# First attention of a fused four-block kernel: bulk weights behind the queries' way over DRAM, and work placed into waits

## The chip, the cores and the metric

One Trainium2 chip, eight cores, one program on all of them. Each pair of cores has one of the four batch items and each core writes half of its tokens. The metric is the device time of the slowest core in microseconds (us); lower is better. Engines are named as the profile names them: PE (matmul) with PEld (its weight loads), DVE, ACT, POOL, SP (which here only issues DMAs).

## The reference, cut to what matters

Four blocks with residuals; every block starts with a layer norm.

```python
x = x + xattn0(layernorm(x), ctx)      # 32 query heads of 8, 8 key groups, S = 256, D = 256, causal, bias b_o
x = x + ffn0(layernorm(x))             # three "bitlinear" products, hidden 704: activations rounded to 8 bit,
                                       # weights to -1/0/1:  clip(round(w / mean|w|), -1, 1) * mean|w|
x = x + xattn1(layernorm(x), ctx)      # 16 heads of 128, 4 key groups, rms norms, rope, ctx keys first
x = x + ffn1(layernorm(x))             # top-2 of 8 experts, low-rank updates (A, B) of base matrices, hidden 896
```

## The kernel before, in words

`build` runs four stages, each an `nc.Block()` in which every engine has its own instruction stream; a block ends when all engines have ended. The engines meet only at semaphores (`wait_ge`). The order of the work is written out by hand.

`first_attention` (L239 to L748) is where most of the change is. Queries, keys and running maxima are split into bf16 parts and stacked on 99 rows, so that one bf16 matmul gives an almost exact fp32 score. The eight key groups g = 0..7 go through a software pipeline of ten steps s = 0..9 on PE: maxima of group s, scores of s-2, turned maxima of s-1 (`turn_maxima`, whose result DVE copies into `Qt` in `rows`), product with the values of s-3, turn of the output of s-4 (`turn`), which DVE divides (`attended`). `turn(k)` waits until `attended(k-1)` has freed its bank.

Groups 0 to 3 get their query rows by matmuls with a pick matrix (`stack_queries`, then ACT or DVE out of PSUM). Groups 4 to 7 get theirs by DMA: POOL writes the three bf16 parts of the upper query half to DRAM (`parked`, L340) and, once these have landed, reads them back into `Qt` in stacked form by three DMAs (L350). PE waits for them ahead of step 4 (`p.loaded["queries"]`).

SP's queue issues nearly all weights in one go at the start (L282 to L298): the small ones for this stage, then WVC, WKC, w12, w3, WK, WV, WQ, tables, WO, WA, WG, 12.4 MB in all. The later stages' fp32 weights are split in place into two bf16 halves on POOL (`split_in_place`, L901), which counts them in `p.split_done`; consumers wait for the count of the weight they use (`p.HAVE`).

The tail of `first_attention`: DVE adds up |w| of the first feed-forward's weights together with ACT, PE sums over partitions (L733), DVE forms the inverse means (`weight_scales`, L519), POOL multiplies and rounds the weights (L367, L370), then splits WQ; DVE clips them (L546 to L558). The output projection's first half (L742, L743) stands between `turn(6)` and `turn(7)`, the second is L748.

`first_ffn` starts on PE with the context's values (`context_value`, L916) and keys (`context_keys`, L929) of the *second* attention, ahead of its own transposes (L859). In `second_attention` POOL ends with the splits of WO, WA, WG, WB, WD, WDA, WDB. `second_ffn` has nothing on POOL; PE starts with matmuls that keep it busy (L85) around the small matmuls of the norm and of the router (L1596 to L1606), and then L1615.

## Time and profile before

| | us |
|---|---|
| median of 3 runs | 246.04 (245.47 to 246.38) |
| the profiled execution, its own time | 246.01 |
| its span on the slowest core (6) | 244.2 |
| spans of cores 0 to 7 | 244.0, 242.3, 237.1, 243.9, 238.0, 240.8, 244.2, 241.9 |
| blocks on core 6 | first attention 0 to 89.4, first ffn to 113.4, second attention to 190.7, second ffn to 244.2 |
| busy on core 6 | PE 188.5, DVE 142.8, POOL 112.4, ACT 96.7 |

A span is from a core's first to its last instruction; the device time is 1.8 us more than the span of the slowest core. The clock column of a stretch is the TensorE clock granted, as a share of full speed: 1.00 is 2.4 GHz, 0.50 is 1.2 GHz. All rows are of core 6.

### The profile page before, as it was taken

How to read it: one execution, taken by the hardware profiler on the slowest of the kernel's cores; microseconds unless marked ns; L12 is line 12 of the kernel's file. 1: busy time of each engine (PE TensorE's matmuls, PEld its weight loads, DVE VectorE, ACT ScalarE, POOL GpSimd, SP SyncE). 2: the span in 40 equal slices, each digit the busy share in tenths (PEclk: the TensorE clock that was granted, in tenths of full speed). 3: DMA queues.
4: the chain of work that ended last, by engine and by line, in shares of the span. 5: the costliest groups of instructions: out<-in, count | busy, mean ns of one | idle time of the engine just before them, and what ended most of it. 6: DMA issues, size and time to landing. Idle time of an engine off the chain costs nothing. (4 is left out here: it accounts for less than half of the span.)

```text
span 244.2 us, 4003 instructions; the slowest of 8 cores (237.1 to 244.2 us)
## 1 busy us (share of the span) xinstructions
PE 188.5 (77%) x1543; PEld 134.6 (55%) x1552; DVE 142.8 (58%) x315; ACT 96.7 (40%) x198; POOL 112.4 (46%) x136
## 2 busy tenths in 40 slices
PE   7249677049679729886899989999960799999995
PEld 2128453016445316533778457677850498988882
DVE  4692873027657555397598768757620356277564
ACT  2013479007437304605354846665430326432221
POOL 8971429800029943003006999999999100000000
PEclk9957997759999968799999999999995569999999
DMA  5999999910000000001999700000000000000000
GB/s 117 255 319 345 294 293 313 286 57 3 0 1 3 0 0 0 3 0 26 270 299 306 242 1 0 3 0 3 1 3 0 0 0 3 0 3 1 3 0 21
DMA packets 12328, 21.20 MB, mean 87 GB/s; under 512 B 2308, under 2 KB 8070, under 8 KB 12054
## 3 DMA queue, kind: packets, MB, share of 16 engines
q1 hardware_dynamic: 10374, 19.48, 25.9%
q0 software_dynamic: 1008, 0.69, 1.3%
q10 hardware_dynamic: 928, 0.79, 1.2%
q8 instruction: 12, 0.20, 0.3%
q14 instruction: 6, 0.05, 0.1%
HBM read 20.72 MB, written 0.33 MB: 86 GB/s over the span
## 5 line engine op out<-in xcount | busy, mean ns | idle before, releaser
L501 DVE TENSOR_REDUCE NM<-pair 128x2 bf16<-128x512 f32 (+1 forms) x24 | 15.9, 687 | 21.5 <-PE pair L641 13.5
L901 POOL TENSOR_TENSOR kv_room<-kv_room 128x512 bf16<-128x512 f32 x6 | 6.6, 1118 | 36.7 <-SPq L1027 17.0
L442 ACT ACTIVATE PT<-pair 128x512 f32<-128x512 f32 x24 | 12.8, 600 | 21.4 <-PE pair L665 21.1
L1666 PE MATMUL d<-zm,WB 128*128 128x256 bf16 x168 | 19.3, 273 | 0.3 <-DVE zm L1542 0.3
L1666 PEld LDWEIGHTS d<-zm,WB 128*128 128x128 bf16 x168 | 16.3, 98 | 2.3 <-issue 0.5
L367 POOL TENSOR_SCALAR raw<-raw,inv 128x704 f32<-128x704 f32 x4 | 3.3, 845 | 23.9 <-DVE inv L519 23.9
L901 POOL TENSOR_TENSOR WB<-WB 128x448 bf16<-128x448 f32 x16 | 14.3, 936 | 0.0
L1090 ACT ACTIVATE E<-c,bias,rq 128x512 f32<-128x512 f32 x16 | 12.3, 774 | 4.9 <-DVE bias L1177 4.9
L1186 DVE TENSOR_TENSOR ropeT<-c,ropeT 128x512 bf16<-128x512 f32 x16 | 10.7, 685 | 5.6 <-ACT ropeT L1098 5.6
L1329 PE MATMUL c<-kv_room,ropeT 128*128 128x128 bf16 x192 | 13.0, 218 | 1.3 <-DVE ropeT L1186 1.2
L1329 PEld LDWEIGHTS c<-kv_room,ropeT 128*128 128x128 bf16 x192 | 11.7, 96 | 2.8 <-DVE ropeT L1186 1.8
L1098 ACT ACTIVATE ropeT<-c 128x512 bf16<-128x512 f32 x16 | 9.2, 599 | 9.4 <-PE c L1316 9.4
L1304 PE MATMUL c<-kv_room,QT 128*128 128x512 bf16 x44 | 12.1, 388 | 0.4
L79 ACT ACT_TABLE_LOAD x8 | 10.3, 1283 | 3.5 <-issue 3.4
L639 PE MATMUL pair<-tri,identb 128*128 128x512 bf16 x8 | 3.3, 408 | 10.7 <-DMA Qt<-parked_q 10.3
L1172 DVE TENSOR_REDUCE nm<-c 128x1 f32<-128x512 f32 x16 | 10.5, 680 | 0.1
L1681 PE MATMUL d<-WQ,WDA 128*128 128x256 bf16 x84 | 10.3, 272 | 0.0
L901 POOL TENSOR_TENSOR WQ<-WQ 128x512 bf16<-128x512 f32 x8 | 9.7, 1250 | 0.0
L1316 PE MATMUL c<-identf,E 128*128 128x128 f32 x64 | 9.1, 273 | 0.0
L1681 PEld LDWEIGHTS d<-WQ,WDA 128*128 128x128 bf16 x84 | 8.2, 98 | 1.0
L85 PE MATMUL pair<-warm 128*128 128x512 bf16 x25 | 7.5, 463 | 1.3 <-POOL warm L302 1.3
L664 PE MATMUL pair<-Qt,Km 99*128 99x512 bf16 x16 | 6.3, 412 | 2.8 <-ACT PT L442 2.8
(303 smaller groups left out, 494.6 us busy)
## 6 DMA issues: line engine op xcount, KB each, us to landing
WB<-WB_in SPq DMA_DIRECT2D x1, 3584.0 KB, 17.2
WQ<-WQ_in SPq DMA_DIRECT2D x1, 2048.0 KB, 17.2
WO<-WO_in SPq DMA_DIRECT2D x1, 2048.0 KB, 22.9
WG<-WG_in SPq DMA_DIRECT2D x1, 1792.0 KB, 18.7
WDA<-WDA_in SPq DMA_DIRECT2D x1, 1792.0 KB, 24.6
raw<-w12T_in SPq DMA_DIRECT2D x1, 1408.0 KB, 14.2
WA<-WA_in SPq DMA_DIRECT2D x1, 1024.0 KB, 26.4
WD<-WD_in SPq DMA_DIRECT2D x1, 896.0 KB, 19.9
```

What stands on the lines that cost most here:

```text
L79: act.activation(p.idle[:, :], p.eps[:, 0:1], function)
L442: act.activation(exps(g)[:, i, :], bank[i][:, :], ACT.Exp).then_inc(s_e, 1)
L501: v.tensor_reduce(out, src, AX.X, ALU.max, negate=True).then_inc(s_fa, 1)
L901: return g.tensor_tensor(half(words, 1), words_f32(words), half(words, 0), ALU.subtract)
L1090: act.activation(E[:, u % 2, h, :], Sb(h)[:, :], ACT.Exp, bias=bias[:, u % 2, h:h + 1], scale=rq[:, 1, REP1 * u + h:REP1 * u + h + 1], acc ...
L1098: act.activation(PTs[:, i % 4, 0, :], turned(u, k)[:, :], ACT.Copy).then_inc(s_phi, 1)
L1172: ch.add(v.tensor_reduce(nm[:, u % 2, h:h + 1], Sb(h)[:, :], AX.X, ALU.max, negate=True))
L1186: v.tensor_tensor(PTs[:, i % 4, 1, :], turned(u, k)[:, :], PTs[:, i % 4, 0, :], ALU.subtract).then_inc(s_plo, 1)
L1304: pe.matmul(Sb(h)[:, :], half(QT[:, REP1 * u + h, :, :], x), half(p.KT[:, u, :, :], y), start=(i == 0), stop=False)
L1329: mm = pe.matmul(bank[6][:, h * P:(h + 1) * P], PTs[:, i % 4, x, h * P:(h + 1) * P], half(p.V[:, k, u * HD1:(u + 1) * HD1, :], y), start=( ...
L1666: mm = pe.matmul(lora(m, w), half(p.WB[:, w, t, m * P:(m + 1) * P, :], x), zm[:, y, w, t, :], start=(i == 0), stop=(i == 3 * ET1 - 1))
L1681: mm = pe.matmul(ranks(t), half(p.WDA[:, m, t * P:(t + 1) * P, :], x), HW[:, y, m, :], start=(m == 0 and i == 0), stop=(m == MT1 - 1 and i ...
```

## The change

- SP: x first, then wk, the masks, wv; then SP waits until wq has landed, issues w12 and w3, waits for the query parts, issues the three writes to DRAM, waits for them, issues the three reads, and only then WVC, WKC, WQ, WK, WV, wo, tables, WO, WA, WG. The six DMAs of the queries leave POOL's queue; wo leaves ACT's.
- The constant rows 96 to 98 of `Qt` for groups 4 to 7 come from one ACT instruction ahead of the norm's square root, instead of POOL's memset and addition (L332, L335). POOL now builds the context parts after the last query part, splits WVC, WKC, WQ, then rounds, then splits WK, WV. `pick` and `pickw` for the second ffn are built on POOL at the end of `second_attention`.
- Start on PE: 17 warming matmuls instead of 12, 2 more ahead of the query projection; the stacks of keys 1 and queries 1 move behind the first maxima; keys 1 use bank 1. ACT loads the table for Exp right after the second query part.
- Pipeline: on PE `turn` stands ahead of `turn_maxima`, `product` last; on DVE `attended` and `weight_scales` stand behind the first of the three maxima of a step. The sums of |w|: DVE takes the second half of w12 (s = 1, 2), ACT keeps the first.
- Tail: the first half of the output projection comes in step 9; ten of the twelve `context_value` matmuls stand between the turns ahead of the last output half, the last two behind it. Rounding and clipping of W3 move into `first_ffn` on DVE, between `diagonals` and the silu products.
- POOL splits WDA and WDB (9 pieces) in `second_ffn`; PE waits for them ahead of the last product. WK and WV are counted as 4 pieces each.

```diff
-PIECES = {"WQ": 8, "WO": 8, "WA": 4, "WG": 7}
+PIECES = {"WQ": 8, "WK": 4, "WV": 4, "WO": 8, "WA": 4, "WG": 7}
+SPLIT_ORDER = "WVC WKC WQ WK WV WO WA WG".split()
+IN_ATTENTION = 20
@@ sync
-                load_weights(p, sp, "WVC WKC")
+                sp.wait_ge(s_wq, 16)
                 sp.dma_start(p.w12, ...)
                 sp.dma_start(p.w3, ...)
-                load_weights(p, sp, "WK WV WQ")
+                for x, (sem, n) in enumerate(((s_qhi, 2), (s_qp, 5), (s_qp, 6))):
+                    sp.wait_ge(sem, n)
+                    sp.dma_start(parked[x].rearrange("r j n -> j r n"), qp[:, x, 1, :]).then_inc(p.loaded["parked"], 16)
+                sp.wait_ge(p.loaded["parked"], 3 * 16)
+                for x in range(3):
+                    sp.dma_start(Qt[row:row + n, G0:2 * G0, :], ...).then_inc(p.loaded["queries"], 16)
+                load_weights(p, sp, "WVC WKC WQ WK WV")
+                sp.dma_start(wo[:, :, :], ...).then_inc(s_wo, 16)
@@ gpsimd
-                g.memset(Qt[ROW_M:ROWS, G0:2 * G0, :], 0.0).then_inc(s_fix, 1)
-                g.tensor_scalar(Qt[ROW_M:ROWS, G0:2 * G0, :], ..., cols[ROW_M:ROWS, 4:5], None, ALU.add).then_inc(s_fix, 1)
+                g.wait_ge(s_qp, 6)
                 ...
-                split_weights(p, g, "WVC WKC WK WV")
+                split_weights(p, g, "WVC WKC WQ")
                 g.wait_ge(s_inv, 1)
                 ...
-                split_weights(p, g, "WQ")
+                split_weights(p, g, "WK WV")
@@ scalar
                 bring_table(p, act, ACT.Sqrt)
+                act.wait_ge(s_cols, 16)
+                act.activation(Qt[ROW_M:ROWS, G0:2 * G0, :]..., p.warm[ROW_M:ROWS, :]..., ACT.Identity,
+                               bias=cols[ROW_M:ROWS, 4:5]).then_inc(s_fix, 1)
                 act.wait_ge(s_var, 1)
                 ...
                 query_high(1)
+                bring_table(p, act, ACT.Exp)
+                stacked("q", 1)
                 act.wait_ge(s_sk, 2)
-                masked_keys(1, bank[5]).then_inc(s_kk, 1)
+                masked_keys(1, bank[1]).then_inc(s_kk, 1)
+                stacked("q", 2)
+                stacked("q", 3)
@@ vector
+                for s in range(G0):
+                    maximum(s, 0)
+                    if s == 7:
+                        weight_scales()
+                    if s >= 5:
+                        attended(s - 5)
+                    maximum(s, 1)
+                    maximum(s, 2)
+                    ...
+                        rows(s - 1)
@@ tensor
                         maxima(s, (0, 1))
+                    if s == 0:
+                        stack("q", 1)
+                        stack_keys(1, bank[1], s_sk)
                     if s >= 2:
                         scores(s - 2)
                     if s < G0:
                         maxima(s, (2,))
                     ...
                     if s >= 4:
                         turn(s - 4)
+                    if 1 <= s <= G0:
+                        turn_maxima(s - 1)
+                    if s == G0:
+                        turn_attended(0)
+                    if s == G0 + 1:
+                        ...                       # first half of the output projection
+                    if s >= 3:
+                        product(s - 3)
                 product(G0 - 1)
                 turn(G0 - 2)
+                context_value(p, pe, 0, 0, 4)
                 turn(G0 - 1)
+                context_value(p, pe, 0, 4, 6)
+                context_value(p, pe, 1, 0, 2)
                 turn_attended(1)
+                context_value(p, pe, 1, 2, 4)
                 ...                               # second half of the output projection
+                context_value(p, pe, 1, 4, 6)
@@ first_ffn
+                v.tensor_scalar(p.W3[:, :, :], p.w3, MAGIC + 1.0, MAGIC, ALU.min, ALU.subtract).then_inc(s_w3, 1)
+                v.wait_ge(s_w3, 1)
+                v.tensor_scalar(p.W3[:, :, :], p.W3[:, :, :], -1.0, None, ALU.max).then_inc(s_w3, 1)
@@ second_attention, gpsimd
-                split_late(p, g, slice(0, None))
+                split_late(p, g, slice(0, IN_ATTENTION))
+                rank_picks(p, g, s_picks)
@@ second_ffn
+            @block.gpsimd
+            def _(g):
+                split_late(p, g, slice(IN_ATTENTION, None))
@@
                 keep_warm(p, pe, bank[2][:, :], 9)
+                pe.wait_ge(p.split_done, p.HAVE["WDB"])
```

## Rows read from the trace of the kernel before

**Rows 1.** Waits of PE: instruction, what released it, us in total, times, longest.

```profile
PE pair L639 <- DMA Qt<-parked_q: 10.3, 1, 10.3
PE d L1596 <- PEq L1027: 7.1, 1, 7.1
PE pair L664 <- ACT PT L442: 2.8, 1, 2.8
PE pair L695 <- DVE xn L512: 2.6, 2, 1.6
PE pair L733 <- DVE xn L512: 1.0, 1, 1.0
```

**Rows 2.** DMA issues: queue, count, size, median us from issue to landing.

```profile
CT<-ctxT_in ACTq DMA_DIRECT2D x1, 256.0 KB, 3.7
X<-x_in SPq DMA_DIRECT2D x1, 256.0 KB, 6.3
wq<-wq0T_in ACTq DMA_DIRECT2D x1, 256.0 KB, 6.8
parked_q<-qp POOLq DMA_DIRECT2D x3, 64.0 KB, 7.3
out<-XO SPq DMA_DIRECT2D x1, 128.0 KB, 1.7
Qt<-parked_q POOLq DMA_DIRECT2D x1, 64.0 KB, 16.1
```

**Rows 3.** Stretches: length, busy PE, PEld, DVE, ACT, POOL, clock, DMA share, GB/s.

```profile
42.30:52.40 10.10, 0.00 (x0) 0.00 (x0) 0.50 (x1) 0.37 (x1) 5.68 (x14) 0.67 0.70 216
52.40:57.80 5.40, 5.32 (x37) 2.93 (x38) 2.48 (x4) 2.70 (x6) 0.00 (x0) 0.66 0.01 3
```

**Rows 4.** Timeline of the start: start, us, engine, line, instruction.

```profile
9.18 2.29 DVE L109 TENSOR_SCALAR xn<-X,ln_mv,ln_rs 128x256 f32<-128x256 f32 x2
11.19 5.59 POOL L335 TENSOR_SCALAR Qt<-Qt,cols 3x2048 bf16<-3x2048 bf16 x1 [0.20 <-POOL Qt L332]
11.83 5.11 DVE L469 CAST kp<-kr 64x256 bf16<-64x256 f32 x1
15.48 0.38 ACT L391 ACTIVATE qp<-pair 128x256 bf16<-128x256 f32 x1 [2.23 <-PE pair L607]
17.85 1.49 PE L584 MATMUL pair<-kp,pick_words 65*99 65x256 bf16 x6 [2.40 <-DVE kp L474]
24.82 0.38 PE L639 MATMUL pair<-tri,identb 128*128 128x512 bf16 x1 [0.46 <-DVE Qt L488]
```

**Rows 5.** Timeline of PE: starts of steps 6 and 8.

```profile
62.65 0.38 PE L639 MATMUL pair<-tri,identb 128*128 128x512 bf16 x1
72.41 0.41 PE L695 MATMUL pair<-identf,OT 128*128 128x128 f32 x2 [1.55 <-DVE xn L512]
```

**Rows 6.** The page's costliest groups: the reductions of the maxima (count, busy, mean ns, idle before).

```profile
L501 DVE TENSOR_REDUCE NM<-pair 128x2 bf16<-128x512 f32 (+1 forms) x24 | 15.9, 687 | 21.5 <-PE pair L641 13.5
```

**Rows 7.** Timeline around the end of the first block and in first_ffn.

```profile
72.02 3.34 POOL L367 TENSOR_SCALAR raw<-raw,inv 128x704 f32<-128x704 f32 x4 [23.89 <-DVE inv L519]
78.68 9.72 POOL L901 TENSOR_TENSOR WQ<-WQ 128x512 bf16<-128x512 f32 x8
83.83 1.13 PE L748 MATMUL pair<-wo,wq 128*128 128x256 f32 x4 [0.47 <-ACT wq L429]
89.82 4.45 PE L916 MATMUL pair<-WVC,CTS 128*128 128x512 bf16 x11 [4.86 <-PEq L279]
82.78 1.42 DVE L546 TENSOR_SCALAR W<-raw 128x1536 bf16<-128x1536 f32 x1
```

**Rows 8.** Stretches around the end of the second attention, columns as in rows 3.

```profile
44.20:48.20 4.00, 0.00 (x0) 0.00 (x0) 0.00 (x0) 0.00 (x0) 3.78 (x13) 0.71 0.95 304
181.30:190.50 9.20, 2.04 (x12) 1.24 (x12) 0.61 (x2) 0.97 (x2) 9.07 (x10) 0.56 0.00 0
190.70:196.70 6.00, 5.65 (x18) 3.46 (x20) 2.26 (x15) 2.34 (x5) 0.00 (x0) 0.50 0.00 0
```

More of the change, by code:

```diff
@@ L269, in first_attention @@
         bank = [p.pair[i // 2][:, i % 2 * 512:(i % 2 + 1) * 512] for i in range(8)]
-        Y = lambda t: bank[(2, 5)[t]][:, 0:D]
+        Y = lambda t: bank[(5, 3)[t]][:, 0:D]
+        parts = [p.w12[:, k, m * HID0:(m + 1) * HID0] for m in range(2) for k in range(KD)]
         (s_x, s_ct, s_wk, s_wv, s_wq, s_wo, s_m, s_cols, s_eng, s_zero, s_pick, s_var, s_sd, s_xn, s_dch, s_tr, s_xT, s_v, s_va, s_k, s_khi, s_kp, s_q, s_qhi, s_qp,
@@ L851, in _ @@
             def _(pe):
-                for t in range(TB):
-                    context_value(p, pe, t)
                 for i in range(2):
```

250 lines of the change are left out of this document (113 added, 137 removed).

## The prediction, made before the change was run

> **What bounds the kernel now.** I read the spans of the cores first, then the waits of PE, then the timeline around each long wait. The kernel is a chain of four blocks, and PE is busy 188.5 us of 244.2, so what counts is where PE stands still with nothing due elsewhere. Three places stand out [rows 1]. Ahead of step 4 of the first attention PE waits 10.3 us for the upper queries to come back from DRAM. Ahead of `first_ffn` it waits 4.86 us [rows 7], and ahead of `second_ffn` 7.1 us, for a block to end. In the two block ends the late engine is POOL: the WQ split runs from 78.68 to 88.40 while PE's last matmul ends at 84.96 [rows 7], and POOL is busy 9.07 us in 181.3 to 190.5 with PE at 2.04 [rows 8].
>
> The query wait is a DMA wait in a full queue: the two-way trip costs 7.3 us (median of three writes) and up to 16.1 us for the last read, while a 128 KB store at the idle end lands in 1.7 us and a 256 KB load at the start in 3.7 us [rows 2]. In the wait itself the DMA engines run at 0.70 share and 216 GB/s with weights that nobody needs yet [rows 3]. The reader should also see that a wait costs more than its length: in the 5.4 us after it the clock is 0.66 with PE busy 5.32 us, and in the first 6 us of `second_ffn` it is 0.50, the lower level of 1.2 GHz [rows 3, 8].
>
> **The start.** Now the first maxima begin at 24.82 [rows 4]. Two terms are nearly certain. POOL's addition on the constant rows runs 11.19 to 16.78 and DVE's small cast beside it takes 5.11 us; that makes PE wait 2.40 us for the key parts [rows 4]. With the addition gone from POOL this goes. Two of the four stacks ahead of the maxima move behind them: one at the half-clock price of 1.49 us per six matmuls, one at about half of it, 2.2 together. That is 4.6. Then x stands first in SP's queue: it lands 6.3 us after issue now, CT of the same size 3.7 [rows 2], at most 2.6 gained. xn took 2.29 us beside POOL's memset; without it I estimate 0.8, so 1.5. Against this the new ACT instruction stands ahead of the square root: 2048 columns, where 256 columns take 0.38 us [rows 4], so between 0.4 and 3.0 us; I take 2.1. It also waits for `cols`, queued behind wq. Sum 4.6 + 2.6 + 1.5 - 2.1 = **6.6** (4 to 8.7, where 4 has the instruction wait for wq's present 6.8 us). The 7 added warming matmuls fit into waits for x and for xT; if they did not, they would cost up to 1.5. First maxima: 18.2.
>
> **The queries.** Step 4 was due 17.5 us after the first maxima (24.82 to the start of the wait at 42.3 [rows 3, 4]), of which 2.8 was PE waiting for the first Exp [rows 1] (its table load; the change loads it in the start, ACT idle there) and about 1.1 the slower clock that followed. Steps 0 to 3 then take about 13, with the two moved stacks inside, as DVE and ACT no longer hold them: step 4 at 31.2. The parts are ready about 1 us into the maxima, 19.2. Write: between 1.7 and 7.3 [rows 2]; by 19 us w12 and w3, 2.2 MB, have landed even at 216 GB/s from 8 us on, so the queue is empty and I take 2.5: 21.7. Reads: three issues and the last landing, between 1.7 and 16.1 [rows 2]; nothing is ahead of them in the queue, so near CT's 3.7 plus the issues, 5: back at 26.7, 4.5 us of slack. So the **10.3** goes whole and so does the **2.8**. PE no longer stands still, so the low clock around and after the wait goes too: 5.32 busy at 0.66 is about 1.8 us [rows 3], and for the stretch right ahead of it, behind the first Exp, I estimate 1.1 more (0 to 1.4): **2.9**.
>
> **The steps.** In steps 5 to 7 PE waits for DVE's division ahead of each turn, 2.6 + 1.0 [rows 1], because it stands behind all three maxima and the copy of the rows. One step takes (72.41 - 62.65)/2 = 4.9 [rows 5], of which 3.7 is left for PE's work when the mean wait of 1.2 is taken off. With the division behind the first maximum DVE has it ready before PE comes to the turn; DVE's own work in a step is three maxima of 0.69 [rows 6] and by my estimate 1.2 for copy and division, 3.3 in all and below PE's, so **3.6** goes. What is late next is the copy of the rows for the scores, about 0.6 us ahead of its need. In steps 3 and 4 DVE also has its sums and I take back **-0.5**. From step 8 to PE's end it is 12.5 now. Ten `context_value` matmuls are added there, 2.1 at full clock, and the waits that they and the output half fill are as long, so nothing (bounds -2 and +2).
>
> **The end of the first block.** PE's end to the next block's first matmul is 4.86 [rows 7]. POOL now: inverse at 72.0, passes 6.7, then WQ 9.72 [rows 7]. With the change: SP starts the bulk at 23.5; queries, WVC, WKC, WQ are 3.4 MB, at 300 GB/s [rows 8] 11.5 us, so WQ is split by 45. The inverse comes at 45, the passes end at 51.7, WK and WV (a quarter of WQ each) at 56.6. PE ends at 46.7 + 12.5 = 59.2. POOL is 2.6 us ahead, so DVE's adds and statistics after PE set the end: 2.4 instead of 4.4, **2.0** (0 to 2.4).
>
> **first_ffn.** 4.45 us of `context_value` leave the head of PE [rows 7]. DVE's norm and rounding run beside it and take over. Between 0 and 4.45, I take 2.3. DVE gets two instructions like L546's 1.42 in its wait for silu, which is shorter than both: -0.5. Sum **1.8**.
>
> **The end of the second attention.** Nine of the ten pieces in 181.3 to 190.5 leave, 9.06 of 9.07; `pick` comes, 3.78 [rows 8]. POOL ends 5.2 us earlier, 1.9 behind PE's last matmul: **5.2** (3.5 to 7.1).
>
> **second_ffn.** PE stands still 2 us instead of 7.1. I take it that the clock mostly stays up over a gap so much shorter. 5.65 us busy at 0.50 [rows 8] hang partly on DVE and ACT: **2.6** (0 to 2.8). POOL's nine splits run in the first 9.1 us; WDA is needed some 20 us later, WDB at the very end, so PE waits for neither.
>
> A row beside this: DVE's cast took 5.11 us beside one POOL instruction of 5.59 us, and then ended with it [rows 4]; the splits are ten instructions in 9.07 us, so one such block costs at most 0.9. By the Trainium skill, "SBUF — State Buffer", "Who interferes with whom", a DVE instruction in a two-port mode, or with two SBUF inputs while POOL reads SBUF, and a POOL instruction exclude each other for the whole instruction, and the one issued first wins. The trace agrees in the cast. The rule speaks against this part of the change; what it would do here is a rival below.
>
> **The sum.** 6.6 + 10.3 + 2.8 + 2.9 + 3.6 - 0.5 + 2.0 + 1.8 + 5.2 + 2.6 = 37.3. The profiled execution took 246.01, the median is 246.04, so it is a typical one: 246.0 - 37.3 = **208.7 us**. Cores 2 and 4, at 237 and 238, have shorter query waits; with these gone the cores should lie within 3 us of each other.
>
> **Rivals.**
> 1. *The way over DRAM is slow by itself.* If the prices of [rows 2] are those of the access pattern and not of the load, the queries are back at 19.2 + 7.3 + 16.1 = 42.6, PE waits 11.4 at step 4 and the low clock follows: 208.7 + 11.4 + 1.8 = 222. For it: no such transfer in an idle queue is in the trace. Against it: the loaded small transfers all cost 6 us and more, the unloaded ones 1.7 to 3.7. 0.07.
> 2. *POOL and DVE block each other* where POOL's work is new: in `second_ffn` every second one of some eight DVE instructions of the norm waits half a split, 2.2 us, and the 2.6 of clock is lost as PE waits: 213.5. Against it: the maxima, which read PSUM, took 687 ns on the mean with POOL's splits beside some of them [rows 6]. 0.12. This is the consequence of the rule above.
> 3. *DVE becomes the bound of the steps.* Its four kinds of work in a step come to 3.3 in 3.7 of PE; if the order loses 0.5 to 1 in each of eight steps, the 3.6 goes again and the start of the steps slips by 2 to 4: 214. 0.11.
> 4. *The bulk comes too late*, the one way to slower. It starts at 23.5 instead of at once. It holds the block only through POOL, whose slack is 2.6. WQ must be later than 37.6 to cost anything, and to eat 37.3 us WV would have to land near 90, that is 4.4 MB in 66 us, 67 GB/s. The trace shows 216 to 304 [rows 3, 8]. 0.01, with 247 or more.
> 5. *The early part is quicker than I think* (the new ACT instruction costs little, PE keeps the full clock from the start): 204. 0.12.
>
> **How the numbers follow.** The forecast has 0.57 and its own range is 205 to 213 from the bounds of the start (2.6 down, 2.1 up), the tail (2 each way) and the block ends. Rivals 2, 3 and 5 are within 203 to 217; out of it are rivals 1 and 4 and the ends of the others, under 2 in 10. About 0.5% is what a measurement of this kernel can tell from no change, 1.2 us; all cases but the fourth are far beyond it: faster 0.97, within it 0.01, slower 0.02.
>
> **What would show it.** The wait L639 on `Qt` is gone, or under 1 us (else rival 1). The first maxima are at 17 to 19. PE's waits on the division are gone and steps 5 to 7 take 3.6 to 3.9 (else rival 3). The first block ends near 61.5, and its last engine is DVE, not POOL (else rival 4). PE's wait ahead of `second_ffn` is 1.5 to 2.5, and the clock in the first 6 us is above 0.9 (else rival 2, with long DVE instructions there). A time above 217 or below 203 would say that one of these steps is wrong as a whole, not only in size.

## The result, and the profile of the changed kernel

The changed kernel takes 219.8 us (median of four runs; before, on the same chip, 246.2), a ratio of 0.892 with a 95% interval of 0.878 to 0.906. I had forecast 208.7 with a range of 203 to 217: the direction was right, the gain is 26.5 us and not 37.3. Executions in which one die ran longer than the other at a lower clock, or that were over 1.5% above the fastest of their kernel, are left out of all further times and ratios (219.5 for the changed kernel and 246.0 before, medians of three runs each), but the profiled executions of `a_queries_alone`, `a_full_rows`, `a_fill_late` (cores 0 to 3) and `a_best` (cores 4 to 7) are of this kind. The expectations, which were written in between, quote medians over all runs. The profiled execution of the changed kernel took 217.9 us, with spans of 212.6 to 216.1 (before: 237.1 to 244.2).

Where the gain was lost shows best when the execution is cut into stages. The medians of the eight cores, each stage counted from its first matmul on PE to that of the next (the first row from the start to the first maxima), in us:

| stage | before | after | change | forecast |
|---|---|---|---|---|
| start | 24.9 | 17.7 | -7.3 | -6.6 |
| rest of the first block | 64.1 | 45.9 | -18.2 | -21.1 |
| first_ffn | 23.3 | 23.5 | +0.2 | -1.8 |
| second attention | 77.3 | 72.1 | -5.2 | -5.2 |
| second_ffn | 51.5 | 53.9 | +2.5 | -2.6 |

The largest miss, 5.1 us, is in `second_ffn`, a stage that got slower. The lines of the changed kernel that answer to those of before, first the timeline of core 5, the slowest (start, us, engine, line, instruction, and in brackets the idle time ahead of it and what ended it):

```profile
6.55 2.00 ACT L368 ACTIVATE Qt<-warm,cols 3x2048 bf16<-3x2048 bf16 x1 [2.23 <-DMA cols<-cols_in]
8.90 0.17 DVE L98 RECIPROCAL ln_rs<-ln_rs 128x2 f32<-128x2 f32 x1 [3.81 <-ACT ln_rs L371]
9.10 0.74 DVE L109 TENSOR_SCALAR xn<-X,ln_mv,ln_rs 128x256 f32<-128x256 f32 x2
10.20 0.29 DVE L455 CAST kp<-kr 64x256 bf16<-64x256 f32 x1
...
16.81 3.60 SPq L295 DMA_DIRECT2D parked_q<-qp  x3
18.61 0.38 PE L626 MATMUL pair<-tri,identb 128*128 128x512 bf16 x1
22.06 1.97 SPq L301 DMA_DIRECT2D Qt<-parked_q  x3
33.23 0.39 PE L626 MATMUL pair<-tri,identb 128*128 128x512 bf16 x1 [0.39 <-DMA Qt<-parked_q]
...
53.20 0.69 PE L734 MATMUL pair<-bo,ones 1*128 1x256 f32 x2
53.82 0.70 PE L735 MATMUL pair<-wo,wq 128*128 128x256 f32 x2
54.45 0.69 PE L734 MATMUL pair<-bo,ones 1*128 1x256 f32 x2
55.07 1.13 PE L735 MATMUL pair<-wo,wq 128*128 128x256 f32 x2
56.13 1.08 PE L669 MATMUL pair<-PT,Vaug 128*32 128x256 f32 x8
58.24 1.08 PE L669 MATMUL pair<-PT,Vaug 128*32 128x256 f32 x8 [0.59 <-ACT OT L414]
...
67.47 1.52 DVE L109 TENSOR_SCALAR xn<-X,ln_mv,ln_rs 128x256 f32<-128x256 f32 x2
```

The cast of the key parts takes 0.29 us for 5.11 in [rows 4], and the 10.3 us wait for the queries [rows 1] is down to 0.39. But the queries are back at 33.2, 9 us behind the end of their last read's issue (24.0), where I had 26.7: the wait is gone with nothing to spare. From 55 on the matmuls of the product take 1.08 us where they take 0.64 at full clock. The stretches of that core and of one that kept its clock (length, busy PE, PEld, DVE, ACT, POOL, clock, DMA share, GB/s):

```profile
48.00:54.00 6.00, 5.21 (x51) 3.00 (x44) 4.25 (x10) 4.20 (x9) 6.00 (x6) 1.00 0.98 309
54.00:58.00 4.00, 3.64 (x22) 1.42 (x22) 1.07 (x2) 0.29 (x1) 4.00 (x7) 0.65 1.00 312
58.00:62.00 4.00, 3.76 (x23) 1.90 (x24) 0.43 (x2) 0.48 (x2) 2.86 (x6) 0.50 0.32 121
...
54.00:58.00 4.00, 3.40 (x43) 1.93 (x36) 0.76 (x4) 0.77 (x2) 4.00 (x8) 1.00 0.92 317
```

The first three lines are core 5, the last is core 0. PE was busy 5.2 of 6 us and 3.6 of 4, and the clock on core 5 still fell to its lower level of 1.2 GHz. Cores 5 and 7 end the block 3 us later for it. Last, the waits of PE on core 5 that are new or longer (us in total, times, longest), and DVE's timeline in `second_ffn`:

```profile
PE d L1655 <- DVEq L1557: 3.1, 1, 3.1
PE d L1620 <- PEq L1046: 2.5, 1, 2.5
PE pair L862 <- DVE hq L820: 2.0, 1, 2.0
```

```profile
163.48 0.97 DVE L1533 TENSOR_SCALAR xnD<-XO,mvD,lsD 128x256 f32<-128x256 f32 x1
...
165.89 0.74 DVE L1541 TENSOR_TENSOR hTd<-hf,hTd 128x256 bf16<-128x256 f32 x1 [0.48 <-ACT hTd L1475]
166.55 1.01 DVE L1545 TENSOR_SCALAR conf<-conf 128x8 f32<-128x8 f32 x1
167.59 0.20 DVE L1546 RECIPROCAL conf<-conf 128x8 f32<-128x8 f32 x1
167.83 0.72 DVE L1547 TENSOR_TENSOR conf<-conf,worth 128x8 f32<-128x8 f32 x1
168.59 0.16 DVE L1550 TENSOR_REDUCE best<-conf 128x1 f32<-128x8 f32 x1
```

The wait ahead of `second_ffn` fell from 7.1 [rows 1] to 2.5, but a 3.1 us wait for the router's choice took its place. An operation on eight numbers per partition takes 1.01 us; in the kernel before (core 6) its line reads 0.17:

```profile
196.84 0.17 DVE L1521 TENSOR_SCALAR conf<-conf 128x8 f32<-128x8 f32 x1 [1.09 <-ACT conf L1453]
```

### The profile page after: what moved, and what is told of

It reads as the page before. It is cut to its first block and busy times, and to the rows that moved or that the text cites. A ratio compares the mean times of both kernels' runs of the same rounds, so it can differ in the third digit from the quotient of the medians.

```text
span 216.1 us, 4028 instructions; the slowest of 8 cores (212.6 to 216.1 us)
## 1 busy us (share of the span) xinstructions
PE 185.8 (86%) x1559; PEld 132.6 (61%) x1559; DVE 141.1 (65%) x317; ACT 97.0 (45%) x196; POOL 101.4 (47%) x134
## 5 line engine op out<-in xcount | busy, mean ns | idle before, releaser
L427 ACT ACTIVATE PT<-pair 128x512 f32<-128x512 f32 x24 | 12.6, 599 | 5.9 <-PE pair L652 5.8
L1206 DVE TENSOR_TENSOR ropeT<-c,ropeT 128x512 bf16<-128x512 f32 x16 | 10.7, 685 | 5.6 <-ACT ropeT L1118 5.6
L1324 PE MATMUL c<-kv_room,QT 128*128 128x512 bf16 x48 | 13.0, 387 | 0.1
L79 ACT ACT_TABLE_LOAD x9 | 11.5, 1283 | 3.0 <-issue 2.8
L1705 PE MATMUL d<-WQ,WDA 128*128 128x256 bf16 x84 | 10.3, 272 | 0.0
L85 PE MATMUL pair<-warm 128*128 128x512 bf16 x32 | 8.8, 431 | 1.3 <-POOL warm L316 1.3
L905 POOL TENSOR_TENSOR WQ<-WQ 128x512 bf16<-128x512 f32 x8 | 8.0, 1042 | 2.8 <-DMA WQ<-WQ_in 2.8
L905 POOL TENSOR_TENSOR WO<-WO 128x512 bf16<-128x512 f32 x8 | 8.0, 1043 | 0.0
L905 POOL TENSOR_TENSOR WVC<-WVC 128x1024 bf16<-128x1024 f32 x1 | 1.9, 1898 | 12.8 <-DMA WVC<-WVC_in 12.8
L1511 ACT ACTIVATE WQ<-hw 128x256 bf16<-128x256 f32 x7 | 2.9, 417 | 10.1 <-DVE hw L1588 10.1
## 6 DMA issues: line engine op xcount, KB each, us to landing
WO<-WO_in SPq DMA_DIRECT2D x1, 2048.0 KB, 15.4
```

Of the source, the lines that this page charges most:

```text
L79: act.activation(p.idle[:, :], p.eps[:, 0:1], function)
L427: act.activation(exps(g)[:, i, :], bank[i][:, :], ACT.Exp).then_inc(s_e, 1)
L905: return g.tensor_tensor(half(words, 1), words_f32(words), half(words, 0), ALU.subtract)
L1206: v.tensor_tensor(PTs[:, i % 4, 1, :], turned(u, k)[:, :], PTs[:, i % 4, 0, :], ALU.subtract).then_inc(s_plo, 1)
L1324: pe.matmul(Sb(h)[:, :], half(QT[:, REP1 * u + h, :, :], x), half(p.KT[:, u, :, :], y), start=(i == 0), stop=False)
L1705: mm = pe.matmul(ranks(t), half(p.WDA[:, m, t * P:(t + 1) * P, :], x), HW[:, y, m, :], start=(m == 0 and i == 0), stop=(m == MT1 - 1 and i ...
```

## The experiments

In the tables, "block" is the rest of the first block, "tail" its part from the scores of step 8 to the second half of the output projection, "router" the stretch of `second_ffn` to the transpose of the chosen masks (L1655). All are medians of eight cores of the profiled execution unless said otherwise. Times are medians of three or four runs; where there is only one or two, this is said. The runs were made on four chips, on which the kernel before took 244.9 to 247.3 us, so two times of this section that lie 1 or 2 us apart say little; where a ratio to the kernel before on the same chip is given, its 95% interval decides (changed kernel: 0.878 to 0.906).

### The queue alone

```diff
@@ the kernel before, SP's queue
-load_weights("WVC WKC"); w12; w3; load_weights("WK WV WQ")
+wait wq; w12; w3; three writes and three reads of the queries; load_weights("WVC WKC WK WV WQ")
```

> The kernel before with the DMA part of the change alone: SP's queue issues w12 and w3 behind wq, then the writes and reads of the query parts, then WVC, WKC, WK, WV and WQ; POOL no longer issues the queries and only waits for their parts. Everything else is as before. My theory (the terms of the sum are separate, and this part is the wait of 10.3 and the clock around it): PE's wait for the parked queries goes, 246.2 - 10.3 - 1.8 to 2.9 = 233 to 234, with the waits for the first Exp and for the divisions still there. Rival: the other placements only filled waits that this part shortens anyway, so it alone gives most of the 26.5, 222 to 226. Second rival: the bulk then comes too late for POOL, which ends the block, and gives 3 or more of it back: 237 or more, with a longer PE wait ahead of first_ffn.

Measured: 235.6 us (one run, the profiled one), 2 us above my 233 to 234, block 52.6 for 64.1, everything behind it within 0.6 us of before, no core waits for the queries. The 11.5 us of the block are a little under the 12.1 to 13.2 of the terms named. So the order of one queue is about two fifths of the gain, and the other placements bring the rest: the first rival falls, and so does the second, as the wait ahead of `first_ffn` did not grow (4.0 us).

### The way of the queries over DRAM

```diff
@@ a_queries_alone, SP
+wait until the queries are back
 load_weights("WVC WKC WQ WK WV")
@@ a_reads_early, SP (a semaphore for each write)
-write 0, write 1, write 2, wait for all, read 0, read 1, read 2
+write 0, read 0, write 1, write 2, read 1, read 2
@@ a_reads_wide, SP
-3 reads of 48, 32 and 16 rows, the source repeated 3, 2 and 1 times
+6 reads of 16 rows
```

> The changed kernel, with one wait more: SP issues the bulk weights only when the queries are back. In the changed kernel the reads were issued at 22.1 to 24.0 and came back at about 33, 9 us, with the bulk issued right behind them. Theory load: the bulk behind them slows them. Then the last read lands 4 to 5 us after its issue, queries back at 28 to 29, PE does not wait for them, and the bulk starts some 4.5 us later, which POOL can take: time 218 to 221, like the changed kernel. Theory pattern (my rival 1 in a smaller size): the reads take 8 us and more by themselves. Then they are back at 32 to 33 as before, the bulk starts 8 to 9 us later, POOL's WK and WV splits end near 69 instead of 61 and hold first_ffn or its end: 221 to 226.

> The changed kernel with that one edit alone: each read of the parked queries is issued behind its own write. Theory size: queries back at 29.5 to 31 on the core where it was 33, no wait at step 4 on any core, first block 45.3 to 45.8 but for the cores whose clock falls in the tail; time 0.5 to 1 less than the changed kernel's 219.8. Rival, fixed latency: unchanged waits of 0.4 to 2 us.

> The changed kernel, and the three reads of the parked queries (48, 32 and 16 rows, the source repeated 3, 2 and 1 times) issued as six reads of 16 rows, one for each term, each a plain copy of 16 rows. In the run with the queries alone the DMA engines were busy 0.26 and 0.11 of the time while nothing but these reads was under way, at 69 and 42 GB/s, against 0.98 and 300 with bulk loads. Theory few engines: a read is spread over as many engines as its repeated pattern allows, 3 and 2 for the two large ones, so they are slow by themselves; as six plain copies over 16 engines they land 1.5 to 3 us after the last issue, which is 2 us later than now for three more issues of 0.65: queries back at 28 to 30 on the core where it was 33, no wait at step 4 on any core, first block within 0.5 of the unwaiting cores, time 0.5 to 1 less than 219.8. Rival, a latency of the way through DRAM: the last read still lands 6 us and more after its issue, with waits of 0.5 to 2.5 us on some cores, and the three more issues make it later: 220 or more.

With the queue to themselves the reads landed 6.7 us after their last issue (23.4 to 30.1 on core 5; 9 with the bulk behind them): of the miss, 2.3 us is the bulk and the rest is the reads' own. The stretches between show how they move (columns as above):

```profile
23.40:27.00 3.60, 3.20 (x25) 1.88 (x23) 3.35 (x6) 2.26 (x4) 0.00 (x0) 1.00 0.26 69
27.00:30.00 3.00, 2.97 (x25) 2.05 (x23) 2.09 (x4) 1.88 (x3) 0.00 (x0) 1.00 0.11 42
```

Three quarters of the DMA engines' time is empty while PE's next work is on its way. That kernel is also slower, 222.7 us in one run, and not where I looked for it. The lines of core 4, DVE and PE:

```profile
55.57 1.54 DVE L540 TENSOR_SCALAR W<-raw 128x1408 bf16<-128x1408 f32 x1 [5.42 <-POOL raw L354]
57.76 0.66 PE L683 MATMUL pair<-identf,OT 128*128 128x128 f32 x2 [6.13 <-DVE xn L498]
```

DVE waits 5.4 us for POOL's pass over the weights, the division of the fifth group stands behind that instruction, and PE waits 6.1 us for the division. On the other cores these waits of PE are 1.2 to 5.6 us, and the clock of the tail falls to 0.64 to 0.88 on all eight. Both together cost the block 6 us (51.9 for 45.9), not at its end but in step 9, through DVE's order. In the changed kernel DVE does not wait for the first half of this rounding on any core, and 0.25 us for the second half on four: on these the bulk is as late as it may be. This is my fourth rival's mechanism, with no slack where I had put 2.6.

Issuing the largest read earlier did not help: 222.3 us, ratio 0.905 (0.899 to 0.911, which overlaps the changed kernel's interval), and five cores wait 0.4 to 2.2 us for the queries. SP's lines of core 5:

```profile
19.35 0.77 SPq L303 DMA_DIRECT2D Qt<-parked_q  x1
20.17 1.26 SPq L296 DMA_DIRECT2D parked_q<-qp  x2
26.60 1.17 SPq L303 DMA_DIRECT2D Qt<-parked_q  x2
```

From the end of the writes' issue (21.4) to the next reads there are 5.2 us (4.3 to 5.8 on the eight cores), where the changed kernel has 1.6: the small writes now stand behind a slow read. Neither theory had this.

The six plain reads settle it:

```profile
Qt<-parked_q SPq DMA_DIRECT2D x6, 64.0 KB, 2.3
```

Each lands 2.3 us after its issue, and no core waits for the queries (0.4 us in the median of the changed kernel). The time is 217.7, ratio 0.883 (0.878 to 0.888), which the intervals do not set apart from the changed kernel. So the reads were slow for their shape, not for the way through DRAM. By the Trainium skill, "DMA: Bandwidth & Descriptors", "Why a DMA increments its semaphore by 16 and not by 1", a transfer is spread over the largest number up to 16 that divides the slowest dimension of both its patterns. By that rule the two large reads, whose source starts with a dimension of 3 and of 2, ran on 3 and 2 engines. The trace agrees: its shares of 0.26 and 0.11 of sixteen engines are 4.2 and 1.8 engines.

### The tail of the first block

```diff
@@ a_values_back, PE
-context_value in five portions in the tail
+context_value(0..1) whole, at the head of first_ffn
@@ a_bias_pool
-pe.matmul(Y(t), p.ones1[:, :], bo[:, :], start=True, stop=False)      # twice
+g.tensor_tensor(p.X[:, t, :], p.X[:, t, :], bo[:, :], ALU.add)         # POOL, behind the context split
@@ a_full_rows, as a_bias_pool, and PE in the place of the bias
+for _ in range(6): pe.matmul(Y(t), p.warm[:, 0:P], p.warm[:, 0:D], start=True, stop=True)
```

> The changed kernel with one part undone: the twelve context_value matmuls stand at the head of first_ffn again, not in the tail of the first block. In the changed kernel the tail (first scores matmul of step 8 to the end) took 14.1 us on a core at full clock, where the kernel before took 12.3 and I had forecast no growth; first_ffn is 1.4 us shorter than before in the median of the cores. Theory placed in waits (my forecast): the tail stays near 14 and first_ffn grows by 1.4 to 2.3, so the kernel is slower by 1.4 to 2.3. Theory added work: the tail was bound by PE, so it falls by 1.8 to 2.5 (12 to 12.3), first_ffn grows by 1.4 to 2.3, and the sum changes by less than 1 us: the move is worth nearly nothing.

> The changed kernel, with the output bias of the first block added to X by POOL (bias loaded on all partitions, two additions of 128x256 behind the context split) and without PE's four one-row float32 matmuls in the tail. In the changed kernel the clock fell to 0.50 to 0.65 at 54 us on two cores of eight, right behind these matmuls, with PE busy 5.2 to 5.7 of 6 us ahead of it, and their tail is 2.9 us longer. Theory one-row matmuls: they cost 1.25 us of PE on every core and bring the low clock; without them first maxima to first_ffn is 44.3 to 44.8 on all eight cores, none at 48. Rival: the fall of the clock comes from something else in the steps; then the median is 44.6 to 45.9 and one or two cores of eight still lie 3 us above it.

> The run with the bias added by POOL, and in the place of the four one-row float32 matmuls twelve bf16 matmuls of 256 columns with all 128 rows (zeros, results overwritten), 1.28 us in all, so that PE's tail is as long again as in the changed kernel. Theory one-row matmuls bring the low clock: tail (step 8 to the second half of the projection) 12.2 to 12.5 on all eight cores, none at 15. Rival, length: the tail is at risk because it is longer; then one or two cores of eight are at 13.5 to 15.3 as in the changed kernel. Time by the first 217 to 218, by the second 219 to 220.

| kernel | time | tail, the eight cores | block |
|---|---|---|---|
| before | 246.0 | 11.2 on all | 64.1 |
| changed | 219.5 | 12.4 to 12.6 on six, 15.2 and 15.4 | 45.9 |
| a_values_back | 222.7, ratio 0.903 (0.887 to 0.918) | 12.2 to 14.2 | 46.8 |
| a_bias_pool | 215.8, ratio 0.878 (0.865 to 0.892) | 10.7 to 11.1 | 44.0 |
| a_full_rows | 216.2 (one run) | 12.1 to 12.4 | 45.6 |

Block and first_ffn together are 70.6 us with the values back and 69.3 with them in the tail: the move is worth 1.3 us and costs the tail nothing, as forecast. What makes the tail longer than before's 11.2 is there without the values too: the new order, with the first half of the projection ahead of the last two products, leaves PE with waits (0.4, 0.6, 0.65, 0.6 and 0.5 us on core 3), which the values fill.

The bias matmuls are the larger matter. Without them the time falls by 3.7 us, more than their 1.25 us of PE (two pairs of 0.62 from start to start in the lines above), though the ratios of the two kernels overlap, and the same core 5 now shows:

```profile
53.25 1.03 PE L739 MATMUL pair<-wo,wq 128*128 128x256 f32 x4
54.21 0.64 PE L674 MATMUL pair<-PT,Vaug 128*32 128x256 f32 x8
```

With full-row matmuls in their place the tail is about as long as in the changed kernel and no core falls. Over all profiles of the changed kernel and its variants, but the one with the late bulk: with the one-row matmuls 20 of 72 tails are above 13.4 us (clock 0.71 to 0.88), without them none of 56 is above 12.5. That the fall of the clock in this place goes with the one-row matmuls is shown by this (in the kernel before they stand in another place, and its tails are 11.2 on all cores). That it is their shape and not the longer tail rests on the eight tails of a_full_rows alone: at a rate of 20 in 72, counted core by core, eight tails without a fall would come up by chance about once in 14. In the profiled execution of a_full_rows (221.4 us) three cores waited 1.9 to 2.6 us for the queries, which is another matter.

### first_ffn

```diff
@@ a_warm_ffn, PE, behind context_keys
+keep_warm(p, pe, U[1][:, 0:512], 9)
@@ a_v_wait, POOL, ahead of the value splits
+g.wait_ge(s_hq, 1)
```

> The changed kernel, with 9 more warming matmuls of 512 columns (results unused) on PE between the context keys and the wait for DVE's hq in first_ffn. In the changed kernel PE waits there 2 us for hq and the granted clock is 0.66 to 0.87 from 66 to 76 us. Theory clock: this stretch costs clock; with the wait filled the clock stays at 1.00 to 76 us and first_ffn (first context key to the end) shortens from 25.1 (median of the cores) to about 23.7, 218 for the median of 219.8. Rival: DVE and ACT, whose speed does not hang on that clock, set the length of first_ffn: clock 1.00 and length within 0.4 us of 25.1, time as the changed kernel's.

> The changed kernel, with POOL's two value splits at the head of first_ffn waiting until DVE has written hq. In the changed kernel they stand beside DVE's xn, which takes 1.52 us on all eight cores against 0.73 in the second attention, where POOL is idle. Theory port: xn 0.73, PE's wait for hq 0.8 shorter, first_ffn 0.8 shorter (22.7 for the median of 23.5), and nothing behind it late. Rival: the two instructions are slow for another reason, or the time is given back where the splits are done later (beside the copy of hqT and the sums): first_ffn within 0.3 of 23.5.

Nine matmuls with no use make `first_ffn` 2.2 us shorter than in the changed kernel's profile (21.3 for 23.5), and the time is 216.8 (one run). The 2.2 is the upper end: in the profiles of eight other variants that leave this stage alone (a_queries_alone, a_reads_early, a_reads_wide, a_pool_after_router, a_pool_fill, a_fill_late, a_bias_pool, a_full_rows) the stage takes 22.1 to 23.5, 22.7 in the middle, against which 1.4 is gained. The stretch from 70 to 80 us, first of the changed kernel, core 5:

```profile
70.00:80.00 10.00, 8.11 (x38) 5.63 (x38) 6.00 (x14) 3.51 (x7) 0.00 (x0) 0.66 0.01 2
```

and of the kernel with the warming matmuls:

```profile
70.00:80.00 10.00, 8.43 (x45) 4.18 (x44) 8.68 (x15) 3.45 (x5) 0.00 (x0) 1.00 0.01 2
```

So the length hangs on the clock: over the first 13 us of the stage it is 0.74 on six cores of the changed kernel (23.3 to 23.5 us) and 0.87 on two (22.4), and with the warming matmuls it is 1.00 on five (20.6). The wait of the value splits gives 2.4 us (21.1; 1.6 against the 22.7 of the other variants), more than its own 0.8: xn takes 0.73 to 0.74 on all eight cores, PE stands still less, and six cores have 0.87 or 1.00 where two had. The time is 218.4, ratio 0.884 (0.878 to 0.891), not apart from the changed kernel's. Beside the splits in their new place the two small products for `sa` (128x2) take 2.03 us instead of 0.36, which nobody waits for.

### POOL beside DVE

```diff
@@ a_pool_after_router, second_ffn, POOL
+g.wait_ge(s_rt, 1)
 split_late(p, g, slice(IN_ATTENTION, None))
@@ a_pool_fill, second attention, POOL (and nothing in second_ffn)
+split_weights(p, g, "WO WA")                 # at the head, before the key splits
-split_weights(p, g, "WO WA WG"); split_late(p, g, slice(0, 20))
+split_weights(p, g, "WG"); split_late(p, g, slice(0, None))
@@ a_fill_late, as a_pool_fill
+g.wait_ge(s_tab, 5)                          # ahead of the early WO and WA
```

> The changed kernel, with one wait more: in second_ffn POOL begins the splits of WDA and WDB only when DVE has chosen the experts (the router's masks are written). Theory port (rival 2 of the prediction in a smaller size): the seven WDA splits slow DVE's norm and router chain, 5.9 us now for what took 2.7 before; with the wait its small instructions fall back from about 0.75 to 1.0 us to 0.2 to 0.4 us, the stretch from the start of second_ffn to the transpose of the masks shortens from 10.4 to 7.5 to 8.2 us on every core, and the time is 2 to 3 us less than that of the changed kernel, 217 for the median of 219.8. Rival (the chain is slow for another reason, or PE does not wait for it): these lengths and the time stay.

> The changed kernel with POOL's splits elsewhere: WO and WA (12 pieces, 12.1 us) at the head of the second attention, where POOL stands idle for 17.1 us, and in return all late pieces in the second attention, none in second_ffn. Theory port: second_ffn has no POOL work beside DVE, its router falls from 10.4 to 6.5 us (as with the wait for the router) and nothing is given back later, second_ffn 51.0 to 51.6 for 53.8; POOL ends near 159.2 instead of 161.9, so the second attention is 1.5 us shorter, unless the splits slow DVE at its head by as much. Sum -2.5 to -4.5. Rival: POOL beside DVE costs the same wherever it stands, so the head of the second attention grows by 2.5 or more and the sum is within 1 us of the changed kernel.

> As the run with WO and WA early, but POOL begins them only when DVE has written its key and query tables in the second attention (about 2.5 us later, with 13 us of idle left). In that run DVE's float32 instructions with both operands in SBUF grew beside the splits (xn 0.73 to 1.46, the key table 0.61 to 2.17, the query table 0.67 to 3.05 us) while those that read PSUM stayed at 0.69, and the second attention grew by 5.1. Theory port by operand: with these three groups ahead of the splits the growth is gone but for the one 128x512 addition with both operands in SBUF (0 to 1.5 us), POOL ends at 159 and no longer ends the block: second attention 70.5 to 72.1 for 77.2, second_ffn 49.9 to 51.5, sum 2 to 5 less than the changed kernel's, 215 to 218. Rival: every DVE instruction beside a split is slowed, or the late end is what cost the 5.1: second attention 75 or more and a time of 219 or more.

| kernel | time | second attention | router | second_ffn |
|---|---|---|---|---|
| changed | 219.5 | 72.1 | 10.4 | 53.9 |
| a_pool_after_router | 219.9 (two runs), ratio 0.898 (0.881 to 0.915) | 72.1 | 6.5 on four cores, 7.9 to 9.1 on four | 53.4 |
| a_pool_fill | 219.7, ratio 0.895 (0.882 to 0.908) | 77.2 | 8.0 | 51.5 |
| a_fill_late | 219.9 (one run) | 72.2 on three, 73.4 to 79.3 on five | 6.5 on all | 49.9 |

With POOL waiting for the router the same DVE instructions read (core 5):

```profile
158.04 0.41 DVE L1534 TENSOR_SCALAR xnD<-XO,mvD,lsD 128x256 f32<-128x256 f32 x1
159.90 0.42 DVE L1542 TENSOR_TENSOR hTd<-hf,hTd 128x256 bf16<-128x256 f32 x1 [0.48 <-ACT hTd L1476]
160.47 0.17 DVE L1546 TENSOR_SCALAR conf<-conf 128x8 f32<-128x8 f32 x1
160.67 0.20 DVE L1547 RECIPROCAL conf<-conf 128x8 f32<-128x8 f32 x1
160.91 0.17 DVE L1548 TENSOR_TENSOR conf<-conf,worth 128x8 f32<-128x8 f32 x1
161.11 0.16 DVE L1551 TENSOR_REDUCE best<-conf 128x1 f32<-128x8 f32 x1
```

That is 3.9 us of the router on the cores with the full clock. Only 1.2 of it reaches the end there (52.6 for 53.8), since the splits now stand beside the masked products, for which PE waits 2.9 us. The whole kernel was not measurably faster.

a_pool_fill went the way of its rival, and its lines tell which instructions pay. DVE at the head of the second attention, core 5, with POOL splitting:

```profile
86.17 1.46 DVE L109 TENSOR_SCALAR xn<-X,ln_mv,ln_rs 128x256 f32<-128x256 f32 x2
87.55 2.17 DVE L1155 TENSOR_SCALAR ropeK<-ropeK,qkw 128x256 f32<-128x256 f32 x2
89.64 3.05 DVE L1155 TENSOR_SCALAR ropeQ<-ropeQ,qkw 128x128 f32<-128x128 f32 x3
92.62 0.68 DVE L1157 TENSOR_TENSOR hT<-c,hT 128x512 bf16<-128x512 f32 x1
```

and in the changed kernel, POOL idle:

```profile
90.99 0.73 DVE L109 TENSOR_SCALAR xn<-X,ln_mv,ln_rs 128x256 f32<-128x256 f32 x2
91.64 0.61 DVE L1154 TENSOR_SCALAR ropeK<-ropeK,qkw 128x256 f32<-128x256 f32 x2
92.17 0.67 DVE L1154 TENSOR_SCALAR ropeQ<-ropeQ,qkw 128x128 f32<-128x128 f32 x3
93.10 0.69 DVE L1156 TENSOR_TENSOR hT<-c,hT 128x512 bf16<-128x512 f32 x1 [0.26 <-ACT hT L1082]
```

Each scaling from SBUF to SBUF now takes 0.7 to 1.1 us, about one split of 1.0 us, whatever its own length (0.2 to 0.4); the subtraction that reads PSUM pays nothing, nor do the reductions and reciprocals above. This is the rule of the Trainium skill, "SBUF — State Buffer", "Who interferes with whom", that the prediction quoted, down to the kinds that it exempts, and the traces agree with it.

With the splits behind those three groups (a_fill_late) the second attention keeps its 72.2 us on three cores, `second_ffn` is 4 us shorter on all eight, and two cores finish at 207.2 and 207.3. Core 4 loses 1 us in the second attention and cores 0 to 3 lose 3 to 7, and the time is 219.9, no better than the changed kernel's. What happened to such cores is the next part.

### All together, and the clock

```diff
@@ a_fill_warm_bias = a_bias_pool + a_warm_ffn + a_pool_fill
@@ a_best = a_bias_pool + a_warm_ffn + a_v_wait + a_fill_late
@@ a_best_warm = a_best, and PE
+keep_warm(p, pe, bank[7][:, :], 7)       # start, ahead of the wait for xn
+keep_warm(p, pe, U[1][:, 0:512], 2)      # first_ffn, behind the one-column means
+keep_warm(p, pe, bank[1][:, :], 11)      # second attention, ahead of the wait for the diagonals
@@ a_best_reads = a_best_warm + a_reads_early
@@ a_best_wide = a_best_warm + a_reads_wide
```

> The changed kernel with three parts together: POOL's splits moved as in the run with WO and WA early, the 9 warming matmuls in first_ffn, and the bias added by POOL. If the three are separate places, as my reading of the traces has it, their gains add: 2.5 to 4.5, 2.2 (measured in the spans of first_ffn) and 1.25 to 4: 219.8 less 6 to 9, that is 211 to 214. If they work through one shared resource (the cores' clock, which one part spends and the other saves) the sum is under 4: 216 or more.

> The changed kernel with four parts: bias by POOL, 9 warming matmuls and the wait of the value splits in first_ffn, WO and WA split behind the tables of the second attention with no split left in second_ffn. If the gains are those of separate places they add: from 216.2 (bias alone) 1.5 to 2.2 for the clock of first_ffn, 0.8 for xn and 2 to 4 for the second half, 209 to 212. If the second attention doesn't take the splits, 214 or more.

> The run with four parts together, with warming matmuls (results unused) where its trace shows PE standing still or busy with one-column matmuls alone ahead of a fall of the clock: 11 ahead of the wait for DVE's diagonals in the second attention (a wait of 2.4 us there, 0.6 in the changed kernel), 2 behind the one-column means in first_ffn, 7 ahead of the wait for xn at the start. In the profile of the four-part kernel the cores whose clock stays at 1.00 take 203.9 to 205.1 us, and those whose clock falls to 0.50 at 100 to 112 us take 212.5 to 218.1, with a second attention of 78.4 to 80.0 instead of 72.2. Theory: this fall comes from the stillness ahead of it, so with it filled the second attention is 72.2 to 72.6 on all eight cores, first_ffn 20.4 to 20.8, all spans 203 to 208 but for a late query wait, and the time 208 to 212. Rival: the clock falls anyway, for what the chip as a whole draws; then half of the cores still show 78 and the time is 215 or more.

> As the run before it, and each of the three reads of the parked queries is issued when its own write has landed (a semaphore each), the largest right behind its write and ahead of the other two writes. The reads are 384 KB together, 1.5 times CT; in the run with the queries alone the last landed 6.7 us after its issue in an empty queue. Theory size (the reads take their 6 to 7 us from the first issue, for their bytes): the first now goes out 3 us earlier, the queries are back 2 to 3 us earlier, the wait at step 4 is 0 on all cores (0 to 2.5 now) and the first block is 43.5 to 44.7 on all of them: time 207 to 210. Rival (a fixed latency behind the last issue): they are back when they were, and one or two cores keep a wait of 1 to 2.5 us with the low clock behind it.

> The run with the five parts and warming matmuls (213.4 us), with the same six plain reads. In it the queries are late by 0.3 to 1.3 us on seven cores of eight. Theory few engines: these waits go, all first blocks take 43.5 to 44.3, and the time is 211 to 213. Rival latency: the waits stay or grow, 213.4 or more.

| kernel | time | ratio | spans of the profiled execution |
|---|---|---|---|
| a_fill_warm_bias | 215.8 | 0.879 (0.868 to 0.890) | 210.8 to 214.0 |
| a_best | 214.3 (one run of eight) | | 203.9 to 218.1 |
| a_best_warm | 213.2 | 0.865 (0.858 to 0.871) | 204.3 to 209.9 |
| a_best_reads | 215.5 | 0.880 (0.874 to 0.886) | 204.8 to 212.5 |
| a_best_wide | 211.2 | 0.861 (0.854 to 0.867) | 202.9 to 208.2 |

The first two did not add up: a_fill_warm_bias is no better than the bias alone (215.8), as its second attention takes 77.1 to 77.2 on all cores, like that of a_pool_fill (77.2 in the median). a_best shows a second loss. Its core 1, around the wait for DVE's diagonals that ends at 103.7:

```profile
97.00:102.00 5.00, 4.69 (x68) 4.51 (x65) 4.83 (x8) 1.73 (x4) 5.00 (x5) 1.00 0.97 289
102.00:107.00 5.00, 3.34 (x9) 1.84 (x9) 4.76 (x6) 2.00 (x4) 3.06 (x3) 0.77 1.01 353
107.00:112.00 5.00, 5.00 (x37) 5.00 (x38) 3.70 (x6) 0.00 (x0) 4.05 (x5) 0.50 0.87 308
```

and its core 0, of the same die, around the same wait, which ends at 96.6:

```profile
95.00:100.00 5.00, 3.44 (x20) 2.48 (x21) 4.91 (x7) 1.50 (x3) 4.06 (x4) 1.00 1.00 322
100.00:105.00 5.00, 4.86 (x50) 3.82 (x51) 4.29 (x7) 3.28 (x6) 4.05 (x5) 1.00 0.57 189
```

Core 0 waits 2.37 us for DVE's diagonals, slowed by POOL, and core 1 waits 1.97 (0.60 in the changed kernel). On core 0 the clock stays at 2.4 GHz and the stage takes 72.2, as on cores 2 and 3 with the same wait: there the longer wait costs nothing. On core 1 the clock drops to 1.2 GHz and the stage takes 79.3, 7 us more, and the kernel's time is that of its slowest core. Cores 4 to 7 take 76.4 to 80.0. With the wait filled (a_best_warm) no second attention is above 75.4, and over the three kernels that fill it none of 24 is above 76, where 8 of 16 are in a_fill_late and a_best. But seven of these eight are of the cores named in the section on the result, and a_best has a single run to compare (214.3, where I had 209 to 212, for 213.2, where I had 208 to 212), so that the filling prevents the fall is made likely by this and not shown, nor is a gain of time. With the plain reads as well no core waits for its queries and the time is 211.2, 8 us under the changed kernel and 14% under the kernel before: the lowest of the study, though its ratio overlaps that of a_best_warm. The early reads repeat their loss here (waits of 2.5 to 3.3 us on four cores, ratio 0.880 for 0.865). In a_best_wide the two cores at clock 1.00 throughout take 202.9 and 203.4 us.

## Why the prediction missed, step by step

The two steps that cost most are that the clock would stay up once PE no longer stands still, and that POOL's splits in `second_ffn` would cost next to nothing.

- **Start, 6.6.** The sum was right (18.6 for 18.2 on core 5, 17.7 in the median), its terms were not. The ACT instruction costs more than my 2.1: it waits 2.2 us for `cols`, takes 2.0, and DVE waits 3.8 us for the root behind it. x in 3.3 us and the shorter work on PE paid for it.
- **Query wait, 10.3, Exp wait, 2.8.** Both went, as forecast. The step "near CT's 3.7 plus the issues, 5" failed: 9 us. CT's rate was no measure for reads of another shape; a_reads_wide shows 2.3 for the right shape. It cost 0.4 to 1 us on five cores directly, and it took all of the 4.5 us of slack. Step 4 was mis-sized as well: steps 0 to 3 take 14.2 us on the cores that do not wait, not 13. The two stacks that moved behind the first maxima take 0.65 us each there, and no term of the sum gives back what the start gained by them. My first rival named the cause, the access pattern, with a price far too high; the way through DRAM as such is not slow.
- **Steps, 3.6.** Right: the steps start at 33.23, 36.75, 40.62, 44.32, 3.7 us apart, and PE's waits on the division are gone. The third rival did not come.
- **Low clock, 2.9.** The step that PE, once it no longer stands still, keeps its clock failed in the tail: it fell behind the one-row matmuls on two of eight cores, 2.8 us, and those cores have the longest spans of the profiled execution (216.1 and 215.5).
- **Tail, nothing.** The values cost nothing, but the new order costs 1.4 us at full clock, inside the bound of 2.
- **Block end, 2.0.** DVE is last and POOL is not, as forecast, 2.7 us from the start of the last projection group to the next block, where it was 5.6: 2.9 gained. The slack of 2.6 was wrong: it lies at DVE's rounding in step 9, and is nil on four cores.
- **first_ffn, 1.8.** Failed: +0.2 in this profile, -0.6 by the middle of the eight other variants. The shorter head let PE stand still 2 us ahead of hq, xn collided with the value splits, and the clock (0.66 from 70 to 80 us on core 5) took the gain back. Filling the wait gives 1.4 to 2.2.
- **Second attention, 5.2.** Right to the tenth.
- **second_ffn, 2.6.** The clock did stay up on six cores of eight (1.00 over the first 6 us, 0.61 and 0.62 on the other two), as forecast; it is worth 1.5 on the router (6.5 for 8.0), not 2.6. Against it stand 3.9 us of DVE behind POOL. Here the step that failed is the choice of evidence. I set the 687 ns of the maxima against the rule, and they read PSUM, which it exempts. I priced one block at 0.9 and did not count that the router is a chain in which seven instructions pay (0.56 + 0.32 + 0.84 + 0.55 + 0.54 + 0.54 + 0.79 = 4.1). The second rival, at 0.12, had this step's course, but for its size (2.2 forecast, 3.9 measured) and for the clock, which it took to be lost; it should have been in the sum.

Of the 9.3 us by which the core medians miss the forecast, 5.1 are `second_ffn`, 2.9 the block, 2.0 `first_ffn`, less 0.7 gained in the start. The 11.1 us by which the median of the runs misses it are 1.8 more because the profiled execution is the quickest of the four. The terms of the sum were read from core 6, though, the slowest before, which waited 10.3 us for the queries where the median core waited 9.0, and took 53.5 us for `second_ffn` where the median core took 51.5. So 1.2 of the block's miss and 2.0 of the 5.1 lie between the cores, and instead the slowest core now carries a clock fall that puts it 2.4 us above the median.

What stays open: why the clock falls on one core and not on its neighbour behind a wait as long, whether filling the wait prevents it, and which of a_best_warm's three warming places does most.

## What to carry to other kernels

Before work is moved onto POOL's free time, list DVE's instructions beside it by where they read: each scaling, cast or two-operand instruction with its operands in SBUF can pay up to one POOL instruction, however small it is (reductions and reciprocals did not here), and a chain pays once per link. When a wait goes, look at what PE does in the place of it: behind a standstill of 2 us the stage was 1.4 to 7 us longer, and behind the one-row matmuls 2.8, on some cores, and the slowest core sets the time; nine warming matmuls in such a wait took nothing from the stage and gave 1.4 to 2.2 us. Ask of a slow DMA first whether its shape spreads it over the engines.

## What was unexpected in the hardware

- Replacing 1.25 us of one-row float32 matmuls by POOL's addition took the time from 219.5 to 215.8 us, and the clock no longer fell in that place (0 tails of 56, for 20 of 72).
- A 2-number DVE operation (128x2) took 1.0 us beside a POOL split, 0.18 without.
- A read of 192 KB ahead of two writes of 64 KB in one queue made the reads behind them 2.7 to 4.2 us later (4.3 to 5.8 us behind the writes' issue on eight cores, for 1.6).
- A wait of 2.37 us left the clock at 2.4 GHz on three cores of a die, and on the fourth it fell to 1.2 GHz behind one of 1.97, for more than 10 us.
